# Three layernorms, a token-mixing layer and gated projections merged into one block, and the last two stages into another

### What does this kernel compute?

```python
# after x = x + _L1_attn_a(layernorm(x)), the softmax over heads
x = x + _L1_ffn(layernorm(x))
x = x + _L1_attn_b(layernorm(x))
x = x + _L1_ffn(layernorm(x))

def _L1_ffn(x):                       # token mixing
    x_prev = concatenate([zeros, x[:, :-1]], axis=1)
    xr = mu_r * x + (1 - mu_r) * x_prev
    xk = mu_k * x + (1 - mu_k) * x_prev
    return sigmoid(xr @ W_r.T) * (square(relu(xk @ W_k.T)) @ W_v.T)

def _L1_attn_b(x):                    # gated linear attention
    x_norm = layernorm(x) * ln_g + ln_b      # x is a layernorm's output already
    q, k, v = split(linear(x_norm, qkv_w, qkv_b))
    g = sigmoid(linear(x, gate_w, gate_b))
    g = g / (mean(g) + 1e-5)
    q, k = elu(q * g) + 1, elu(k * g) + 1
    # causal cumulative k v' and k, per head; divide; project with proj_w
```

### What was edited?

The block behind the softmax over heads now issues the weight loads itself and runs the layernorm, the mixing layer, the second and third layernorm and the gated projections, chunk by chunk. The mixing layer forms x_prev + mu * (x - x_prev) on VectorE, with GpSimd left out, and VectorE alternates squares with products and sums. The layernorm of a layernorm comes from the first one's variance v: with rstd = exp(-0.5 ln(v + eps)), the factor of both together is exp(-0.5 ln(v (1 + eps) + eps^2)), so the third pass of centring and variance matmuls is gone. GpSimd clears its tiles from the start of the block. The tiles of intermediate results are shared between the stages. After the linear attention (unchanged) one block runs the last layernorm and mixing layer and stores each chunk of x when its sum is done.

The body of the gated projections keeps its instructions and their order, but for the gain and shift (moved into `TwiceNormed`) and the normed gate, which is written over the reciprocals. The diff, cut to its core:

```diff
+class MixFFN:
+    R_BANKS = (0, 1, 5, 4)
+    K_BANKS = (2, 3, 6, 7)
+    def __init__(self, nc, s, x, n_pad, w, mu, ps, before, work, sems):
+        self.nc, self.x, self.n_pad, self.w, self.mu, self.ps, self.before = nc, x, n_pad, w, mu, ps, before
+        self.mixed_n, self.r, self.k, self.k2, self.o = work
+        self.diff = s.sb("difference", [P, 2, CW])
+        self.s, self.b = sems, NC * sems.runs
+        sems.runs += 1
+    def x_done(self, eng, c):
+        eng.wait_ge(self.s.added, self.b + c + 1)
+        eng.wait_ge(self.s.gated, self.b + NC)
+        eng.wait_ge(self.s.relu, self.b + NC)
+    def tensor_head(self, pe, c):
+        for m, bank in enumerate((self.R_BANKS[c], self.K_BANKS[c])):
+            pe.wait_ge(self.s.mixed, 2 * self.b + 2 * c + m + 1)
+            self.nc.tensor.matmul(self.ps[:, bank], (self.w["r"], self.w["k"])[m], self.mixed_n[:, m, chunk(c)], start=True,
+                                  stop=True).then_inc(self.s.product, 1)
+    def tensor(self, pe, then):
+        for c in range(NC):
+            pe.wait_ge(self.s.squared, self.b + c + 1)
+            if c < 2:
+                pe.wait_ge(self.s.gated, self.b + c + 1)
+            else:
+                pe.wait_ge(self.s.relu, self.b + c - 1)
+            if then and c == 3:
+                then.centre(pe, 0)
+            self.nc.tensor.matmul(self.ps[:, c], self.w["v"], self.k2[:, chunk(c)], start=True,
+                                  stop=True).then_inc(self.s.value, 1)
+        if then:
+            then.centre(pe, 1)
+            then.variance(pe, 0)
+    def scalar(self, act):
+        for c in range(NC):
+            act.wait_ge(self.s.product, 2 * self.b + 2 * c + 1)
+            self.nc.scalar.activation(self.r[:, chunk(c)], self.ps[:, self.R_BANKS[c]], ACT.Sigmoid).then_inc(self.s.gated, 1)
+            act.wait_ge(self.s.product, 2 * self.b + 2 * c + 2)
+            self.nc.scalar.activation(self.k[:, chunk(c)], self.ps[:, self.K_BANKS[c]], ACT.Relu).then_inc(self.s.relu, 1)
+    def vector(self, dve):
+        nc, n_pad = self.nc, self.n_pad
+        for c in range(NC):
+            self.before.scale(dve, c)
+            self.before.wait(dve, c)
+            if c >= 2:
+                dve.wait_ge(self.s.mixed, 2 * self.b + 2 * c - 2)
+            last, this = n_pad[:, c * CW:(c + 1) * CW], n_pad[:, 1 + c * CW:1 + (c + 1) * CW]
+            nc.vector.tensor_tensor(self.diff[:, c % 2], this, last, ALU.subtract).then_inc(self.s.differed, 1)
+            dve.wait_ge(self.s.differed, self.b + c + 1)
+            for m in range(2):
+                nc.vector.scalar_tensor_tensor(self.mixed_n[:, m, chunk(c)], self.diff[:, c % 2], self.mu[:, m:m + 1], last,
+                                               ALU.mult, ALU.add).then_inc(self.s.mixed, 1)
+        def square(c):
+            dve.wait_ge(self.s.relu, self.b + c + 1)
+            nc.vector.tensor_tensor(self.k2[:, chunk(c)], self.k[:, chunk(c)], self.k[:, chunk(c)],
+                                    ALU.mult).then_inc(self.s.squared, 1)
+        def add(c):
+            dve.wait_ge(self.s.value, self.b + c + 1)
+            dve.wait_ge(self.s.gated, self.b + c + 1)
+            nc.vector.tensor_tensor(self.o[:, chunk(c)], self.ps[:, c], self.r[:, chunk(c)], ALU.mult)\
+                .then_inc(self.s.multiplied, 1)
+            dve.wait_ge(self.s.multiplied, self.b + c + 1)
+            nc.vector.tensor_tensor(self.x[:, chunk(c)], self.o[:, chunk(c)], self.x[:, chunk(c)],
+                                    ALU.add).then_inc(self.s.added, 1)
+        square(0)
+        square(1)
+        for c in range(NC):
+            add(c)
+            if c + 2 < NC:
+                square(c + 2)
...
+class TwiceNormed(LayerNorm):
+    def __init__(self, nc, norm, const, x, out, ps, tiles, x_done, s, gained, gain, shift):
+        super().__init__(nc, norm, const, x, out, ps, tiles, x_done)
+        self.to_gained, self.gain, self.shift = gained, gain, shift
+        self.log2 = s.sb("log_both", [P, 2, CW])
+        self.rstd2 = s.sb("rstd_both", [P, 2, CW])
+        self.twice = s.sb("normed_twice", [P, 2, CW])
+        self.logged_once = s.sem("once_logged")
+        self.rooted_both = s.sem("both_rooted")
+        self.out_once = s.sem("once_out")
+        self.gained = s.sem("gained")
+    def root(self, act, c):
+        nc, norm, b = self.nc, self.norm, self.b
+        act.wait_ge(norm.var, b + c + 1)
+        nc.scalar.activation(self.t.log[:, c % 2], self.ps[:, 7], ACT.Ln,
+                             bias=self.const["eps"][:]).then_inc(self.logged_once, 1)
+        if c >= 2:
+            act.wait_ge(self.rooted_both, c - 1)
+        nc.scalar.activation(self.log2[:, c % 2], self.ps[:, 7], ACT.Ln, bias=self.const["eps_squared"][:],
+                             scale=1.0 + EPS).then_inc(norm.logged, 1)
+        act.wait_ge(self.logged_once, c + 1)
+        if c >= 2:
+            act.wait_ge(norm.out, b + c - 1)
+        nc.scalar.activation(self.t.rstd[:, c % 2], self.t.log[:, c % 2], ACT.Exp, scale=-0.5).then_inc(norm.rooted, 1)
+        act.wait_ge(norm.logged, b + c + 1)
+        nc.scalar.activation(self.rstd2[:, c % 2], self.log2[:, c % 2], ACT.Exp, scale=-0.5).then_inc(self.rooted_both, 1)
+    def scale(self, dve, c):
+        nc, norm, b = self.nc, self.norm, self.b
+        dve.wait_ge(norm.rooted, b + c + 1)
+        nc.vector.tensor_tensor(self.to[:, chunk(c)], self.ps[:, 4 + c % 3], self.t.rstd[:, c % 2],
+                                ALU.mult).then_inc(self.out_once, 1)
+        dve.wait_ge(self.rooted_both, c + 1)
+        if c >= 2:
+            dve.wait_ge(self.gained, c - 1)
+        nc.vector.tensor_tensor(self.twice[:, c % 2], self.ps[:, 4 + c % 3], self.rstd2[:, c % 2],
+                                ALU.mult).then_inc(norm.out, 1)
+        dve.wait_ge(norm.out, b + c + 1)
+        nc.vector.tensor_scalar(self.to_gained[:, chunk(c)], self.twice[:, c % 2], self.gain, self.shift, ALU.mult,
+                                ALU.add).then_inc(self.gained, 1)
...
+class GatedProjections:
...
+    def tensor_head(self, pe, c):
+        self.before.wait(pe, c)
+        self.nc.tensor.matmul(self.ps[:, c], self.w["gate"], self.n[:, chunk(c)], start=True, stop=True).then_inc(self.gate_ps, 1)
...
+    def pool(self, pool):
+        nc, v_ext, v_pad = self.nc, self.v_ext, self.v_pad
+        nc.gpsimd.memset(v_pad[:], 0.0).then_inc(self.cleared, 1)
+        nc.gpsimd.memset(v_ext[:, :, P:2 * P], 1.0).then_inc(self.ones_in, 1)
+        pool.wait_ge(self.cleared, 1)
+        for g in range(4):
...
-            layernorm(nc, norm, c, x, n)
+            mixing = Loads(nc, si, dram, ("mix_mu", "mix_w"), "l1b_mix")
+            linear = Loads(nc, Scope(nc, inner, "l1c"), dram, ("la_w", "la_vec", "la_v_b", "la_mask", "la_head_cols",
+                                                               "la_ones_pad"), "l1b_la")
+            mw, w = mixing.tiles["mix_w"], linear.tiles
+            mix, mu = dict(r=mw[:, 0:P], k=mw[:, P:2 * P], v=mw[:, 2 * P:3 * P]), mixing.tiles["mix_mu"]
+            tiles = NormTiles(si)
             with ExitStack() as deep:
                 sd = Scope(nc, deep, "gla")
-                xn = sd.sb("normed_twice", [P, T])
                 q = sd.sb("q", [P, T])
                 k = sd.sb("k", [P, T])
                 v_ext = sd.sb("v_and_ones", [P, NT, 2 * P])
                 v_pad = sd.sb("v_padded", [P, NT, HEADS, 32])
-                layernorm(nc, norm, c, n, xn)
                 lw, lv = w["la_w"], w["la_vec"]
                 la = dict(q=lw[:, 0:P], k=lw[:, P:2 * P], v=lw[:, 2 * P:3 * P], gate=lw[:, 3 * P:4 * P],
-                             proj=lw[:, 4 * P:5 * P], v_b=w["la_v_b"][:], head_mask2=w["la_mask"][:],
-                             head_cols=w["la_head_cols"], ones_pad=w["la_ones_pad"])
-                vec = dict(ln_g=lv[:, 0:1], ln_b=lv[:, 1:2], q_b=lv[:, 2:3], k_b=lv[:, 3:4], gate_b=lv[:, 4:5],
-                              proj_b=lv[:, 5:6])
-                gated_projections(nc, c, n, xn, la, vec, q, k, v_ext, v_pad)
+                          proj=lw[:, 4 * P:5 * P], v_b=w["la_v_b"][:], head_mask2=w["la_mask"][:],
+                          head_cols=w["la_head_cols"], ones_pad=w["la_ones_pad"])
+                vec = dict(q_b=lv[:, 2:3], k_b=lv[:, 3:4], gate_b=lv[:, 4:5], proj_b=lv[:, 5:6])
+                with ExitStack() as first:
+                    sr = Scope(nc, first, "r1")
+                    ps = sr.ps("acc", [P, 8, CW])
+                    two, three = sr.sb("mixed_or_linear", [P, 2, T]), sr.sb("exp", [P, 2, T])
+                    xg, gate, rs, o = (sr.sb(name, [P, T]) for name in ("relu_or_gained", "gate", "squared_or_gate_norm",
+                                                                        "product"))
+                    ln1 = LayerNorm(nc, norm, c, x, n, ps, tiles)
```

(124 more changed lines are left out.)

224 lines of the change are left out of this document (101 added, 123 removed).

### Where does the old version spend its time?

How to read it: one execution, slowest core, us unless ns; L and a number is a source line. 1 busy time by engine, 2 the same in 40 slices (tenths; PEclk the granted TensorE clock), 3 DMA queues, 4 the chain that set the end, 5 groups by cost and what they waited for, 6 DMA issues and landing times. The chain is left out here.

```text
span 2630.2 us, 35092 instructions
## 1 busy us (share of the span) xinstructions
PE 2336.9 (89%) x13635; PEld 880.7 (33%) x13635; DVE 1863.9 (71%) x1618; ACT 1620.0 (62%) x1974; POOL 1078.0 (41%) x436
## 2 busy tenths in 40 slices
PE   4999999999999998885999999999999999997787
PEld 2444444444444443431222222222222222222353
DVE  4554546464555551543899999999999999996565
ACT  2333333333343334544999999999999999994533
POOL 1576767676776765000232323323323323322201
PEclk7899999999999998997999999999999999998889
DMA  2010101000010102003111120110110110110000
GB/s 87 13 33 6 37 10 30 17 22 17 23 25 14 33 2 80 6 0 76 24 17 14 15 29 13 16 17 13 28 17 13 16 17 13 17 14 17 0 2 17
DMA packets 214598, 56.65 MB, mean 22 GB/s; under 512 B 197025, under 2 KB 209057, under 8 KB 213793
## 3 DMA queue, kind: packets, MB, share of 16 engines
q1 hardware_dynamic: 213568, 54.21, 10.4%
q10 hardware_dynamic: 864, 0.20, 0.0%
HBM read 29.05 MB, written 4.19 MB: 13 GB/s over the span
## 5 line engine op out<-in xcount | busy, mean ns | idle before, releaser
L895 POOL TENSOR_TENSOR hs_exps<-hs_exps,hs_r_total 128x2560 f32<-128x2560 f32 x64 | 361.4, 5648 | 841.2 <-ACT hs_r_total L1047 841.2
L550 ACT ACTIVATE aa_probs<-aa_slot 128x1024 f32<-128x1024 f32 (+1 forms) x320 | 286.5, 895 | 521.0 <-PE aa_slot L481 300.0
L578 POOL TENSOR_TENSOR aa_den<-aa_den,aa_probs 128x1024 f32<-128x1024 f32 (+3 forms) x264 | 533.2, 2020 | 98.6 <-ACT aa_probs L550 76.7
L1029 ACT ACTIVATE hs_rounded<-hs_slot 128x1024 bf16<-128x1024 f32 x512 | 487.7, 1067 | 17.9 <-PE hs_slot L952 17.8
L1037 ACT ACTIVATE hs_exps<-hs_slot 128x1024 f32<-128x1024 f32 x512 | 476.6, 1050 | 21.0 <-PE hs_slot L952 20.2
L1103 DVE TENSOR_TENSOR hs_exps<-hs_exps,hs_total 128x2048 f32<-128x2048 f32 (+1 forms) x192 | 393.6, 2105 | 26.9 <-ACT hs_total L1044 26.9
L642 DVE TENSOR_REDUCE aa_part_max<-aa_slot 128x2 f32<-128x1024 f32 (+3 forms) x288 | 304.4, 1087 | 117.0 <-PE aa_slot L458 74.0
L952 PE MATMUL hs_slot<-l1a_q_stack,l1a_k_tile 48*128 48x512 bf16 x2048 | 354.9, 388 | 23.8 <-DMA l1a_k_tile<-part_scratch 17.3
L944 PE MATMUL hs_slot<-hs_maxima,net_w_neg_ident_bf 128*128 128x512 bf16 x1024 | 288.3, 384 | 72.8 <-DVE hs_maxima L1083 72.8
L494 PE MATMUL aa_acc_y<-aa_probs,aa_values 128*64 128x512 f32 (+3 forms) x1280 | 309.7, 563 | 0.0
L1091 DVE TENSOR_TENSOR hs_part_sums<-hs_exps 128x2048 f32<-128x2048 f32 x128 | 289.8, 2300 | 9.3 <-ACT hs_exps L1037 9.3
(11 more groups left out here) (216 smaller groups left out, 2476.3 us busy)
## 6 DMA issues: line engine op xcount, KB each, us to landing
aa_across_swapped<-aa_across SPq DMA_DIRECT2D x128, 128.0 KB, 2.3
l1a_k_tile<-part_scratch SPq DMA_DIRECT2D x756, 16.0 KB
l0b_w_ff_tw<-in_ff_tw SPq DMA_DIRECT2D x2, 2048.0 KB, 10.8
l1a_v_padded<-l1a_v_by_token SPq DMA_DIRECT2D x256, 16.0 KB, 2.0
part_scratch<-ph_parts SPq DMA_DIRECT2D x8, 384.0 KB, 3.6
l1a_q_stack<-part_scratch SPq DMA_DIRECT2D x48, 64.0 KB
trig_w_trig<-in_trig SPq DMA_DIRECT2D x1, 2048.0 KB, 7.4
aa_weights<-in_aa_pairs SPq DMA_DIRECT2D x8, 192.0 KB, 2.2
```

Source lines behind the costliest of these rows:

```text
L550: nc.scalar.activation(probs_of(step[2:])[:, :, a:], sl[:, :, a:], ACT.Exp, scale=1.0 / 8.0).then_inc(act_read, 1)
L578: nc.gpsimd.tensor_tensor(dst, dst, src, ALU.add).then_inc(added, 1)
L895: nc.gpsimd.tensor_tensor(e, e, rtot[:, None, :].broadcast_to([P, POOL_HEADS, CW]), ALU.mult).then_inc(pool_scaled, 1)
L1029: nc.scalar.activation(rounded[:, g % 2, places(j)], slot[:, no % SLOTS], ACT.Copy).then_inc(read, 1)
```

### How long did it take before?

| what | value |
|---|---|
| profiled execution | 2632.17 us, its span 2630.2 us |
| busy in the span | PE 2336.9 us (89%), DVE 1863.9 (71%), ACT 1620.0 (62%), POOL 1078.0 (41%) |
| first mixing layer, 2436.0 to 2453.0 us | PE 12.58, DVE 14.71, ACT 6.06, POOL 7.95 us busy |
| second layernorm, 2453.0 to 2467.0 us | PE 8.03, DVE 4.00, ACT 8.72 us busy |
| gated projections, 2482.0 to 2508.0 us | PE 19.24, DVE 25.17, ACT 19.68, POOL 14.17 us busy |
| last mixing layer, 2607.5 to 2624.5 us | PE 12.05, DVE 15.27, ACT 6.06, POOL 7.95 us busy |
| a VectorE operation on 128x512 in these stages | about 0.63 us in a row, 0.69 us alone |
| square, Ln, Exp, sigmoid, relu of 128x512 on ScalarE | 0.60, 0.69, 0.63, 0.69 (0.60 in the mixing layer), 0.60 us |
| loading a table of functions on ScalarE | 1.28 us |
| clearing the padded values on GpSimd | 6.92 us, and 2.09 us for the ones |

### Faster or slower?

Faster: a run takes 1.6% less time than it did.

The kernel after takes 2589.57 us, the median of four runs (2584.79 to 2590.57), beside 2628.14 us for the kernel before (four runs, 2623.82 to 2632.01): a ratio of 0.9839, with a 95% interval from 0.9825 to 0.9854, or 38 to 46 us less. The forecast was 2589 us, with a range of 2578 to 2601 us.

The account below looks back on a forecast made before the run. No engine is full; dependencies within a chunk and engines meeting at stage ends bound the changed stretches. Savings of 34 - 2 + 6 + 1.5 = 39.5 us take 2628.5 to 2589 us, range 2578 to 2601.

Parts of the forecast that it names:

- Nothing is full there; dependencies and the ends of the blocks bound it: Changed stretches, 92.3 and 35.2 us: no engine full; dependencies within a chunk and engines meeting at stage ends bound them.
- The first result comes after 5.0 instead of 11.2 us: First block: first layernorm result 5.0 us after the softmax's last sum, not 11.2, without weight loads in a block ahead.
- The mixing layer ends after 24.5 us: First block: VectorE nearly without a gap, 10.5 us chunk operations, 7.5 squares, products and sums, 1.5 waits; ends near 24.5 us.
- TensorE and ScalarE begin the merged layernorm meanwhile, and ScalarE is done after 33.5 us: First block: merged layernorm begins during mixing; four roots of 2.6 us and the squares keep ScalarE until about 33.5 us.
- The projections take 25 us from the table load, 1 us less, since gain and shift no longer meet GpSimd's clearing: Gated projections: table load to last VectorE operation 25 us instead of 26.0, VectorE having done gain and shift already.
- 58.5 us were forecast: First block: ends near 58.5 us after the softmax's last sum, 34 us earlier than before.
- 2 us for VectorE slowed by GpSimd's clearing: First block: 2 us given back because GpSimd's clearing now meets the first layernorm and mixing.
- the fourfold slowdown: VectorE operations beside GpSimd's clearing at 2.5 us each; with engines running in turn, could end near 2632 us; slower: 0.01.
- The last block takes 24.5 us, and the store 3 us: After attention's last sum: 24.5 us instead of 30.6, 6 us saved; store about 3 us instead of 4.6, 1.5 saved.
- 34 - 2 + 6 + 1.5 = 39.5 us: Whole gain: first block 34, clearing minus 2, last block 6, store 1.5 us, all on the path that sets the end.

Follow-up runs that it names:

- the second comparison: Both kernels run once more, unchanged: the kernel before took 2630.07 us against 2631.03 us, the kernel after 2586.54 us, ratio 0.9840.
- The four partial changes: After with separate blocks, 2609.04 us; before with only layernorms merged, 2615.72; only last block new, 2624.37; only loads issued in the layernorm's block, 2626.01; each against before, 2632.64.

### Why was the prediction right, and which of its terms were not?

**The main cause.** The changed stages and what lies between them gave 36.9 us, from the softmax's last sum to the end of the span (213.8 us before, 176.9 us after, the same again in a second pair of traces). Half of it is the interleaving: with the six stages put back into blocks of their own, and everything else of the change kept, the kernel took 2609.0 us, 19.5 us more than the kernel after by the ratios and 20.1 us more by the traces. The other half, 16.8 us before rounding, came with the stages still separate. Its two large pieces are one layernorm pass instead of two (10.3 us) and no block that only issues the loads (6.2 us):

| stretch | before | after, separate blocks | after |
|---|---|---|---|
| softmax's last sum to first layernorm result | 11.2 | 5.0 | 5.1 |
| from there to the end of the mixing layer | 26.7 | 27.2 | 21.4 |
| two layernorms, in the others one merged | 28.0 | 17.7 | 13.1 |
| gated projections | 26.4 | 26.4 | 21.3 |
| linear attention, unchanged code | 86.3 | 86.2 | 85.5 |
| last layernorm and mixing layer | 30.6 | 31.9 | 27.8 |
| store | 4.6 | 2.7 | 2.7 |
| sum | 213.8 | 197.1 | 176.9 |

Both halves contain some of TensorE's clock, for which the forecast had no term. In the first block the granted clock was 0.85 before, 0.88 with separate blocks and 0.98 after. The 6.2 us are 4.2 us of later start (TensorE idled 5.55 us instead of 1.39 us before its first centring) and some 2 us of clock: the first two chunks were centred in 3.75 us at a granted clock of 0.50, where it was 1.96 us at 1.00 in the kernel after. In the separate blocks TensorE was busy 6 us longer with the same 120 products than in the kernel after; how much of that lay on the path was not measured.

**"Nothing is full there; dependencies and the ends of the blocks bound it": right.** Interleaving alone took 20 us from stages with the same instructions. It works where one stage's head runs under the other's tail: the gate's four products were made between the layernorm's, so the four sigmoids ran in 2.42 us without a gap instead of the 4.84 us before.

**"The first result comes after 5.0 instead of 11.2 us": right.** It came after 5.1 us. With nothing but the loads moved into the layernorm's block it also came after 5.0 us.

**"The mixing layer ends after 24.5 us": it took 26.5.** VectorE did run nearly without a gap, but where an operation reads the result of the one before, the step takes 0.72 us from start to start (2411.18, 2411.91) and not the 0.63 to 0.69 counted. Four chunks took 11.6 us instead of 10.5, and squares, products and sums 9.8 us instead of 9.0.

**"TensorE and ScalarE begin the merged layernorm meanwhile, and ScalarE is done after 33.5 us": the step with the largest error, 38.2 us.** By the forecast's own terms (four roots of 2.6 us and four squares of 0.6 us, 12.8 us) ScalarE would have begun at 20.7 us. It began at 24.2 us and took 14.0 us, because it waited for TensorE again between the chunks (1.12 and 1.10 us). Of the late start 2.6 us lie in the order of TensorE's queue. The first chunk of x was summed at 2426.54 us, 20.5 us after the softmax's last sum, but its centring stands behind the wait for the fourth square. The timeline of all engines in the kernel after, with the mixing layer's fourth square, the centring and ScalarE's first square of the layernorm:

```profile
2428.39 0.68 DVE L1344 TENSOR_TENSOR r_squared_or_gate_norm<-r_relu_or_gained 128x512 f32<-128x512 f32 x1
...
2429.12 1.13 PE L86 MATMUL r_acc<-net_x,net_w_centre 128*128 128x512 f32 x2 [0.80 <-DVE r_squared_or_gate_norm L1344]
...
2430.29 0.60 ACT L115 ACTIVATE l1b_squared<-r_acc 128x512 f32<-128x512 f32 x1 [4.13 <-PE r_acc L86]
```

The centring began at 2429.12 us, 2.6 us after its input was there, while ScalarE sat idle for 4.13 us. That another order would win these 2.6 us was not tried.

**"The projections take 25 us from the table load, 1 us less, since gain and shift no longer meet GpSimd's clearing": the time was 22.6 us, and the reason was wrong.** Gain and shift had held VectorE back by 1.3 us, but TensorE's queue came right behind. With the layernorms merged and no interleaving they were gone from the projections, and VectorE just waited 9.45 us for ScalarE's first reciprocal: the stage took 26.2 us, where it was 26.4 us. TensorE's timeline in the kernel before shows its products one behind the other from the stage's start, none of them held up by gain and shift (gates, means of the gates, first half of q and k, v, second half of q and k):

```profile
2482.71 5.37 PE L1625 MATMUL gp_acc<-net_normed,l1b_w_la_w 128*128 128x512 f32 x8 [2.50 <-PEq L153]
2487.92 3.60 PE L1628 MATMUL gp_acc<-gp_gate,net_w_mean 128*128 128x512 f32 x8
2491.36 3.60 PE L1621 MATMUL gp_acc<-gp_gained,l1b_w_la_w 128*128 128x512 f32 x8
2494.79 3.73 PE L1635 MATMUL gp_acc<-l1b_w_la_w,gp_gained 128*128 128x128 f32 x32
2498.36 3.60 PE L1621 MATMUL gp_acc<-gp_gained,l1b_w_la_w 128*128 128x512 f32 x8
```

The products of v end 16.2 us after the stage's start, with the layernorms merged 16.5 us, and in the kernel after 11.4 us, because the gate's products are made ahead. Behind them it takes VectorE some 10 us to the end in all three. So what shortened the projections is the early gate products. The 2.4 us won here against the 25 us took back half of the 4.7 us that the layernorm ended too late: the block ended after 60.9 us, where 58.5 us were forecast.

The table load itself costs the 1.28 us of its row: the first sigmoid starts 1.29 us after it. The Trainium skill ("ScalarE: Activation LUTs", "What ACT_TABLE_LOAD costs") gives 1283 ns for the load, which agrees, and 1380 ns more for a drain at each switch, of which this trace shows nothing: the load starts 0.01 us behind the last exponential.

**"2 us for VectorE slowed by GpSimd's clearing": it cost nothing, and the fourfold slowdown that it was taken from was misread.** The forecast read 10.09 us for four operations of gain and shift as 2.5 us each. Its first operation and the clearing beside it, each by itself in the timeline of the kernel before:

```profile
2482.68 6.92 POOL L1661 MEMSET gla_v_padded<- 128x8192 f32 x1 [38.04 <-POOLq L153]
```

```profile
2482.72 7.16 DVE L1676 TENSOR_SCALAR gp_gained<-gla_normed_twice,l1b_w_la_vec 128x512 f32<-128x512 f32 x1 [0.39 <-PEq L153]
```

The first took 7.16 us and ended 0.3 us after the 6.92 us clearing. The second took 2.1 us and ended 0.3 us after the second clearing (2.09 us). The last two took 0.53 us each. With only the last block new, one such operation took 8.90 us, through both clearings, and the other three 0.53 us. So these one-input operations were not slowed but held until the clearing beside them ended. In the kernel after the clearing lay beside the first layernorm results and mixing operations, as GpSimd's rows show:

```profile
2406.62 6.92 POOL L1721 MEMSET gla_v_padded<- 128x8192 f32 x1 [6.96 <-POOLq L889]
2413.49 1.81 POOL L1722 MEMSET gla_v_and_ones<- 128x2048 f32 x1
```

None of them was held. The difference of two tiles in SBUF took 0.69 us at 2411.91 us, beside the clearing, and 0.69 us at 2559.52 us, with GpSimd idle. From the first layernorm result to the last sum it was 21.4 us with the clearing and 21.5 us without. The Trainium skill ("SBUF — State Buffer", "Who interferes with whom") describes this as a lock that VectorE or GpSimd holds for a whole instruction: the other one is blocked if it is a VectorE instruction in a two-port mode, which `tensor_scalar` can enter, while one with two inputs in SBUF is blocked only by a GpSimd instruction that reads SBUF and not by one that only writes, as a clearing does. The traces agree: `tensor_scalar` with one input tile was held for 7.16 us and the difference of two tiles took its 0.69 us. Which mode the held operations ran in no trace shows.

**"The last block takes 24.5 us, and the store 3 us": 27.8 and 2.7 us.** Of the terms in the sum this one was the furthest off, 2.8 us saved where 6 were forecast. Of the 3.3 us, 1.3 are a slower start than the 5.0 us taken, and 2.0 the longer mixing layer, as in the first block. The start is TensorE's clock. The windows table of the layernorm's start, first of the kernel before, then of the kernel after:

```profile
2594.90:2598.00 3.10, 2.62 (x6) 0.98 (x6) 0.09 (x1) 2.48 (x3) 0.00 (x0) 1.00 0.00 0
```

```profile
2552.40:2556.00 3.60, 3.14 (x4) 1.34 (x5) 0.07 (x1) 1.88 (x2) 0.00 (x0) 0.58 0.00 0
```

In the kernel before the granted clock was 1.00 (2.4 GHz) and two chunks were centred in 1.96 us; in the kernel after it was 0.58, mostly the lower level, and they took 3.62 us. In both, TensorE had done the same attention work ahead of it, with idle stretches; why it stood at one level in one kernel and at the other in the next is open. The slow start (6.32 us) was there again with only the last block new, and also with only the loads moved, where the last block was the old one.

**The sum.** Terms of 34 - 2 + 6 + 1.5 = 39.5 us were forecast for stages that gave 31.4 + 2.8 + 1.9 = 36.1 us, and the attention 0.8 us more. The medians differ by 38.6 us, and by 44.5 us (2631.0 and 2586.5) in the second comparison. So 2 to 8 us of the measured gain lie ahead of the changed stages, where every engine runs the same instructions. The four partial changes gained 4 to 10 us more than their rows show, too, so it points to a slower part in the kernel before and not to this change. 1.7 us of it are seen, the softmax's end, 24.1 us against 22.4 us. The windows of the two traces show TensorE's granted clock there, before and after:

```profile
2408.00:2411.00 3.00, 3.00 (x20) 0.60 (x16) 0.11 (x1) 0.00 (x0) 0.19 (x1) 0.50 0.00 0
```

```profile
2398.00:2401.00 3.00, 3.00 (x20) 0.59 (x24) 1.59 (x1) 0.00 (x0) 1.67 (x1) 0.77 0.00 0
```

What the rest is stays open. That the forecast met the time to the microsecond is luck: 39.5 us were forecast where the changed stages gave 36.1, and gains that it had not counted filled the gap. The mechanism, chains per chunk and meetings that bound the stages, was right.

### What carries over to other kernels?

Where stages are short and no engine is full, count a chain per chunk and put one stage's head under the tail of the one before: half of this gain came from order alone. Then check each in-order queue for an instruction that is ready but stands behind a wait for something later. Time spent by an engine beside a longer chain of another is worth nothing when it is removed: look for what would end the wait next, as ScalarE's reciprocal and TensorE's queue did here. Look at the operations of a row by themselves before taking their mean as a price. For changes of a few microseconds compare stage lengths in traces, which repeated within 0.2 us, and not the whole kernel's time, which moved by ten.

### What did the runs show of the hardware that was not expected?

- The lower clock level came back at the same places in a second execution of the same program (last layernorm's first result after 6.32 and 6.31 us, or 4.83 and 4.84 us). It changed place when code far ahead was changed: the same block then took 6.32 us with the loads moved. The second layernorm's first result took 4.83 us in one program and 7.26 us in another, with the same instructions.
- Beside a clearing on GpSimd (128x8192 float32, 6.92 us) a one-input float32 `tensor_scalar` of VectorE did not end before the clearing did: 7.16 us, and 8.90 us through two clearings, instead of 0.53 to 0.55 us. A two-input difference beside the same clearing kept its 0.69 us.
- The idle time just ahead does not tell the level. Before the second layernorm TensorE idled 3.52 us in the kernel before and in the one with the layernorms merged; the granted clock at its start was 1.00 in the one and 0.50 in the other.
